# A two-layer graph network on one core: edge products in two partition halves, 78 pulled tiles, one-hots made tile by tile, and the combining product behind the scatters

## The chip, the cores and the metric

The kernel runs on one core of one Trainium2 chip. The metric is the device time of one execution in microseconds (us). The engines are named as the profile names them: PE (TensorE), PEld (its weight loads), DVE (VectorE), ACT (ScalarE), POOL (GpSimd) and SP (SyncE).

## The reference, cut to what matters

There are 3125 nodes with 96 features and 53125 edges, sorted by destination; every edge carries 32 attributes.

```python
h = relu(layernorm(x))                                   # layer 0
x = x + segment_sum(h[src], dst) / deg @ W.T + h @ B.T
h = relu(layernorm(x))                                   # layer 1
msg = relu(h[src] + edge_attr @ We + be)
t = h + segment_sum(msg, dst)
t = relu(t @ W1 + b1) @ W2 + b2
x = x + relu(batch_norm(t))
```

## The kernel before, in words

The edges are cut into 416 tiles of 128 (`TILE`), 8 tiles to a group (`TILES_PER_GROUP`), 52 groups, four to a round. As the edges are sorted, a tile reaches only a short window of destination nodes. The node features of a layer lie in DRAM as a table (`tables[layer]`); POOL fetches the rows of a tile's sources with one indirect DMA for each tile.

**Layer 0** goes in 26 periods of 16 tiles (`PERIOD`). Six tiles of a period are gathered (L434) and scattered by PE with a one-hot of the destination (`scatter_gathered`, L1272). The other ten, a unit, need no gather: PE multiplies one-hots of the source's place and of its block (`lo_onehot`, `key_onehot`, made by DVE at L629 and in part by ACT at L994 and L1004) into counts of sources by destination (`count_pair`, L1318), ACT copies them (L1019), PE multiplies them by the node features held as three bf16 parts (`multiply_blocks`, 25 blocks, L1332), DVE adds the three parts (`dense_sum`, L724), and PE spreads the result over the window (`combine_slots`, L1341). DVE adds both windows into `sums[0]` (L698). A period on PE is: counts of unit u with the multiplies of unit u-1 between them, small products on the side (`AUX_FIRST`), combine of u-1, scatter of u, and at some periods the neighbour product of a chunk of nodes (L1281). Six chunks of nodes are completed on the way; DVE and ACT normalise each and SP writes it to the table of layer 1.

**Layer 1** goes group by group. Of each of the first 50 groups seven tiles are gathered (L483) and the eighth is pulled: DVE makes a one-hot of its sources against all nodes (`make_pull_onehot`, one instruction of 25 x 128 columns, L679), and PE multiplies it by `h1_parts` (25 products, L1233) behind one wide edge product (L1230). The edge products of the gathered tiles are fp32 products over 33 partitions (32 attributes and a row of ones), in two PE instructions each (L1238). They lie in two sets of PSUM banks, used in turn by even and odd groups. Then DVE adds rows and products (L666), and the three parts of the pulled tile (L670), ACT applies the relu (L1103), PE scatters the messages (L1216) and DVE adds the window to `sums[1]`.

The order is written out by hand for each engine. PE in group g does the pulled and edge products of group g+1 and then the scatter of group g:

```python
edge_products(*ahead, is_pulled(ahead[1], last_round), general=False)
scatter_messages(r, k, general=False)
```

DVE in group g does the sums of g, the pull one-hot of g+2, the destination one-hot of g+1, and waits for the scatter of g. POOL issues the gathers in order; a group's rows may be overwritten four groups later, so its wait is `pool.wait_ge(summed, 2 * (group - SLOTS) + 2)`. The dense layers of layer 1 (L1292, L1298) run for each chunk as its sums are complete; the transposes of `h` for them (L1166) stand ahead of the first group.

## Time and profile before

| what | value |
|---|---|
| median of 3 runs | 750.82 us (749.96 to 750.88) |
| the profiled execution | 750.54 us, of which 748.7 us are the span from the first to the last instruction |
| PE, PEld busy | 610.2 us (81%), 490.8 us (66%) |
| DVE busy | 497.7 us (66%) |
| ACT busy | 239.7 us (32%) |
| POOL busy | 515.4 us (69%) |
| mean granted PE clock | 0.899 of full speed |

Busy times are shares of the whole span. All times of rows are counted from the span's start.

### The profile page before, as it was taken

Reading aid. Unit: us, or ns where it says so; the run is one execution under the profiler, and the core shown is the slowest. Engines: PE = TensorE matmul, PEld = TensorE weight load, DVE = VectorE, ACT = ScalarE, POOL = GpSimd, SP = SyncE. Lnnn points to the kernel's source line nnn. Section 1 sums busy time; section 2 is a strip of 40 time slices with the busy share of each in tenths; the row PEclk is TensorE's granted clock in tenths of the full one; section 3 lists DMA queues with packets and bytes.
Section 4 is the critical chain, followed back from the end, with each engine's and each line's share of the span. In section 5 each row is a group of like instructions: output and inputs, shape, how many; then the busy total and the mean of one; then the engine's idle time right before and its main releaser. Section 6 shows DMA issues by size and latency. Waiting matters only on the chain.

```text
span 748.7 us, 12433 instructions
## 1 busy us (share of the span) xinstructions
PE 610.2 (81%) x4413; PEld 490.8 (66%) x4413; DVE 497.7 (66%) x795; ACT 239.7 (32%) x506; POOL 515.4 (69%) x541
## 2 busy tenths in 40 slices
PE   0059889787878539999899999998999989898954
PEld 0048778686767527788676767776667768676743
DVE  7868777787887435777677556667655676666223
ACT  3477767585867321111111111111111111111112
POOL 8477777777771067777777777777777777777740
PEclk9999989999999859999899999998989989989655
DMA  5411121121220012332232222232322222322212
GB/s 144 93 34 40 41 54 38 41 53 41 54 50 9 9 41 62 69 72 60 62 70 62 62 61 61 61 65 60 69 61 60 61 62 61 70 62 61 47 24 65
DMA packets 40850, 42.48 MB, mean 57 GB/s; under 512 B 23791, under 2 KB 30547, under 8 KB 40795
## 3 DMA queue, kind: packets, MB, share of 16 engines
q0 software_dynamic: 16704, 25.69, 17.2%
q1 hardware_dynamic: 15692, 11.62, 6.0%
q10 hardware_dynamic: 8399, 4.47, 2.3%
q8 instruction: 31, 0.51, 0.3%
q14 instruction: 24, 0.20, 0.1%
HBM read 38.14 MB, written 3.60 MB: 56 GB/s over the span
## 4 chain that ended last, share of the span: by engine, by line
POOL 46%; issue 17%; DVE 15%; PE 14%; ACT 2%; DVEq 1%; DMA 1%; POOLq 0%; SPq 0%; ACTq 0%
POOL rows L483 46%; DVE onehot_space L629 7%; PE psum L1332 5%; PE psum L1272 3%; PE psum L1318 2%; DVE lo_onehot L629 1%; PE psum L1341 1%; DVE dense_sum L724 1%; PE psum L1281 1%; DVE x_mid L829 1%; PE psum L1411 1%; PE psum L1205 1%; DVE h2T_space L703 1%; DVE sums L698 1%; DVE block_stats L502 1%
## 5 line engine op out<-in xcount | busy, mean ns | idle before, releaser
L483 POOL DMA_INDIRECT rows<-feature_table,src_idx x366 | 346.1, 946 | 147.8 <-issue 110.9
L434 POOL DMA_INDIRECT rows<-feature_table,src_idx x156 | 153.0, 981 | 57.0 <-issue 56.7
L1233 PE MATMUL psum<-h_parts,onehot_space 125*128 125x288 bf16 x1250 | 192.0, 320 | 0.0
L1233 PEld LDWEIGHTS psum<-h_parts,onehot_space 125*128 125x128 f16 x1250 | 131.7, 109 | 67.4 <-issue 22.5
L1103 ACT ACTIVATE message<-message 128x480 f32<-128x480 f32 x104 | 54.2, 523 | 377.1 <-DVE message L666 375.6
L679 DVE TENSOR_TENSOR onehot_space<-pulled_src,psum 125x3200 f16<-125x3200 int32 x50 | 173.8, 3478 | 0.0
L666 DVE TENSOR_TENSOR message<-rows,psum 128x480 f32<-128x480 f32 x104 | 48.0, 503 | 147.9 <-DMA rows<-feature_table,src_idx 126.8
L1332 PE MATMUL psum<-h_parts_space,countsT 125*120 125x291 bf16 x650 | 106.9, 297 | 0.6 <-DVE sums L698 0.6
L1238 PE MATMUL psum<-w_edge_wide,edges 33*128 33x96 f32 x732 | 95.7, 281 | 0.0
L1238 PEld LDWEIGHTS psum<-w_edge_wide,edges 33*128 33x128 f32 x732 | 87.1, 191 | 13.1 <-issue 13.1
L1216 PE MATMUL psum<-onehot,message 128*96 128x76 f32 x832 | 86.0, 259 | 9.7 <-ACT message L1103 9.6
L1318 PE MATMUL psum<-onehot_space,lo_onehot 128*128 128x300 f16 x260 | 58.2, 308 | 41.9 <-ACT countsT L1019 22.5
L1332 PEld LDWEIGHTS psum<-h_parts_space,countsT 125*120 125x120 f16 x650 | 87.1, 139 | 5.9 <-issue 0.7
L629 DVE TENSOR_TENSOR onehot_space<-psum,key 128x1500 f16<-128x1500 f32 x52 | 88.9, 1710 | 1.7 <-issue 1.7
L1019 ACT CAST countsT<-psum 125x600 f16<-125x600 f32 x130 | 85.2, 656 | 13.0 <-PE psum L1318 12.8
L1216 PEld LDWEIGHTS psum<-onehot,message 128*96 128x96 f32 x832 | 78.2, 172 | 15.2 <-ACT message L1103 10.8
L1230 PE MATMUL psum<-w_edge_wide,edges 33*128 33x288 f32 x100 | 41.8, 502 | 30.8 <-DVE onehot_space L679 26.7
L1318 PEld LDWEIGHTS psum<-onehot_space,lo_onehot 128*128 128x128 f16 x260 | 25.0, 105 | 50.8 <-ACT countsT L1019 26.5
L698 DVE TENSOR_TENSOR sums<-sums,psum 96x76 f32 (+2 forms) x104 | 23.7, 228 | 50.5 <-PE psum L1216 25.3
L994 ACT ACTIVATE lo_distance<-constants_sb,lo 128x128 f16<-128x128 f32 x130 | 52.8, 409 | 7.3 <-issue 7.3
L1230 PEld LDWEIGHTS psum<-w_edge_wide,edges 33*128 33x128 f32 x100 | 16.1, 201 | 38.2 <-DVE onehot_space L679 20.4
L629 DVE TENSOR_TENSOR onehot<-psum,dst_rel 128x608 f32<-128x608 f32 x52 | 40.7, 783 | 0.0
(109 smaller groups left out, 408.0 us busy)
## 6 DMA issues: line engine op xcount, KB each, us to landing
rows<-feature_table,src_idx POOLq DMA_INDIRECT x522, 2.5
edges<-edge_attr SPq DMA_DIRECT2D x52, 128.0 KB, 2.4
pulled_src<-pulled_sources ACTq DMA_DIRECT2D x52, 62.5 KB
feature_table<-h SPq DMA_DIRECT2D x6, 210.0 KB
x_sb<-x SPq DMA_DIRECT2D x3, 210.0 KB
out<-x_mid SPq DMA_DIRECT2D x3, 210.0 KB
feature_table<-h SPq DMA_DIRECT2D x4, 126.0 KB
feature_table<-h SPq DMA_DIRECT2D x2, 168.0 KB
```

The costliest lines, as they stand in the source:

```text
L434: nc.gpsimd.indirect_dma_start(out=rows[:, u % SLOTS, j, 0:FEAT], out_offset=None, in_=tables[0], in_offset=bass.IndirectOffsetOnAxis(ap=s ...
L483: nc.gpsimd.indirect_dma_start(out=rows[:, k, j, 0:FEAT], out_offset=None, in_=tables[1], in_offset=bass.IndirectOffsetOnAxis(ap=src_idx[: ...
L629: return nc.vector.tensor_tensor(made, numbers.rearrange("p (o n) -> p o n", o=1).to_broadcast(shape), of_edge.rearrange("p (t o) -> p t o ...
L679: nc.vector.tensor_tensor(pull_onehot[:, k % 2], pulled_src[:, k, :].rearrange("p (o e) -> p o e", o=1).to_broadcast(shape), own_nodes_ps. ...
L1019: nc.scalar.copy(countsT[:, u % 2, :, 2 * pair:2 * pair + 2, :].rearrange("p b t n -> p t b n"), pair_ps[n % 2].rearrange("p t (b n) -> p ...
L1103: nc.scalar.activation(message[:, tiles], message[:, tiles], ACT.Relu).then_inc(message_ready, 1)
L1216: last = nc.tensor.matmul(window_ps[here][0:width], lhs(j), onehot[made][:, j, :], start=(j == 0), stop=(j == TILES_PER_GROUP - 1))
L1230: nc.tensor.matmul(pulled_rows, edges[:, k % EDGE_SLOTS, PULLED * TILE:], w_edge_wide[:], start=True, stop=False)
L1233: nc.tensor.matmul(pulled_rows, pull_onehot[:, k % 2, b, :], h1_parts[:, b].rearrange("s i f -> s (i f)"), start=False, stop=(b == BLOCKS ...
L1238: last = nc.tensor.matmul(edge_ps[parity][half][:, j - tiles.start], edges[:, k % EDGE_SLOTS, j * TILE:(j + 1) * TILE], w_edge_sb, start=T ...
L1318: last = nc.tensor.matmul(psum[:, 1 + 2 * (n % 2) + t % 2, 0:KEYS], lo_onehot[:, u % 2, t, :], key_onehot[:, u % 2, t, :], start=True, sto ...
L1332: last = nc.tensor.matmul(dense_ps, countsT[:, u % 2, b].rearrange("p t n -> p (t n)"), h_parts[:, b].rearrange("s i f -> s (i f)"), start ...
```

## The change

Layer 1: the pulled tiles go from 50 to 78, two of each even group and one of each odd group, made ready in batches of three tiles (384 edges). Gathers in layer 1 go from 366 to 338. The pull one-hots are made block by block, 25 DVE tensor_scalar instructions for each batch, fp16 in SBUF to fp16 in SBUF against one number of each partition; ahead of them one instruction centres the batch's sources and turns them to fp16. Thirteen blocks are made in an even group, twelve in an odd one. The edge attributes lie in two halves, tiles 0 to 3 from partition 0 and tiles 4 to 7 from partition 64, each loaded by a DMA of its own, and PE's edge products alternate between the halves and between two PSUM banks. There is one set of these banks instead of two, so the edge products of group g+1 wait for the sums of group g. The wide product is gone: the pulled tiles' edge products are added onto their pulled rows. The loops over rounds are written out. Loads of the sources of pulled tiles grow from 62.5 KB a group to 192 KB a batch.

Layer 0: the key one-hots are made by ten tensor_scalar instructions of 300 columns a period, again fp16 in SBUF, instead of two of 1500 columns against PSUM; ACT makes four of the ten `lo_onehot` tiles instead of five, DVE six. The scatter comes ahead of the combine, and multiplies run one pair of counts later. DVE's order follows. The transposes of chunks 0 to 3 for layer 1 move into layer 0's periods, those of chunks 4 and 5 behind the first four groups of layer 1. In the last period the 25 one-hots of the first batch are put between DVE's steps. The one-hots, counts and `sums[0]` share one piece of SBUF.

The diff, cut to its core:

```diff
-PULLED = TILES_PER_GROUP - 1
-LAST_PULLED = 1
+PULLED = (2, 1)
+PULLED_BANKS = ((3, 4), (6,))
+BATCH = sum(PULLED)
+N_BATCHES = N_GROUPS // 2
+BATCH_EDGES = BATCH * TILE
 EDGE_SLOTS = 2
-MESSAGE_TILES = (range(0, 5), range(5, TILES_PER_GROUP))
+HALF_GROUP = TILES_PER_GROUP // 2
+EDGE_ROWS = (0, TILE // 2)
...
+EARLY_TURNED = [c for c in range(N_CHUNKS) if CHUNK_PERIODS[c] + 3 < PERIODS]
+for c in EARLY_TURNED:
+    for half in range(2):
+        AUX_LAST[CHUNK_PERIODS[c] + 2 + half].append(("turned1", c, half))
+LATE_TURNED = [(c, half) for c in range(len(EARLY_TURNED), N_CHUNKS) for half in range(2)]
...
+        edges = sb("edges", [EDGE_ROWS[1] + EDGE_FEAT + 1, EDGE_SLOTS, HALF_GROUP * TILE])
...
+        edge_ps = [psum[:, 1 + half, 0:HALF_GROUP * FEAT].rearrange("p (t f) -> p t f", f=FEAT) for half in range(2)]
...
                     dve.wait_ge(counted, PAIRS * (u - 1))
-                if half == 1:
-                    compare(lo_onehot[:, u % 2, tiles], numbers_ps[:, 0:TILE], lo[:, first + tiles.start:first + tiles.stop])
-                compare(key_onehot[:, u % 2, tiles], numbers_ps, key[:, first + tiles.start:first + tiles.stop]
-                        ).then_inc(key_onehot_ready, 1)
+                compare(lo_onehot[:, u % 2, places], numbers_ps[:, 0:TILE],
+                        lo[:, first + places.start:first + places.stop])
+                for j in range(tiles.start, tiles.stop):
+                    last = nc.vector.tensor_scalar(key_onehot[:, u % 2, j], key_numbers[:],
+                                                   key[:, first + j:first + j + 1], None, ALU.is_equal)
+                last.then_inc(key_onehot_ready, 1)
...
+            def add_edge_terms(group, slot, tiles, rows_before):
+                dve.wait_ge(gathered[1][slot], rows_before + 16 * tiles)
+                dve.wait_ge(edge_terms, 2 * group + 2)
                 for half in range(2):
-                    here = slice(MESSAGE_TILES[half].start, min(MESSAGE_TILES[half].stop, tiles))
-                    added = nc.vector.tensor_tensor(message[:, here], rows[:, k, here, 0:FEAT],
-                                                    edge_ps[parity][half][:, 0:here.stop - here.start], ALU.add)
-                    if half == 1 and pulled:
-                        added = nc.vector.tensor_reduce(message[:, PULLED],
-                                                        pulled_ps[parity].rearrange("e i f -> e f i"), AX, ALU.add)
+                    here = slice(half * HALF_GROUP, min((half + 1) * HALF_GROUP, tiles))
+                    added = nc.vector.tensor_tensor(message[:, here], rows[:, slot, here, 0:FEAT],
+                                                    edge_ps[half][:, 0:here.stop - here.start], ALU.add)
+                    if half == 1 and tiles < TILES_PER_GROUP:
+                        banks = PULLED_BANKS[0] if tiles == TILES_PER_GROUP - 2 else PULLED_BANKS[1]
+                        added = nc.vector.tensor_reduce(
+                            message[:, tiles:], psum[:, banks[0]:banks[-1] + 1, 0:3 * FEAT].rearrange(
+                                "p t (i f) -> p t f i", i=3), AX, ALU.add)
...
+            def centre_sources(batch):
+                dve.wait_ge(pulled_src_loaded[batch % 2], (batch // 2 + 1) * 16)
+                nc.vector.tensor_scalar(centred_src[:, batch % 2], pulled_src[:, batch % 2], -float(CENTRE), None,
+                                        ALU.add).then_inc(sources_centred, 1)
+            def pull_onehots_of(batch, blocks):
+                if blocks.start == 0:
+                    centre_sources(batch)
+                    dve.wait_ge(sources_centred, batch + 1)
+                    if batch > 1:
+                        dve.wait_ge(pulled, BATCH * (batch - 1))
+                    if batch == 0:
+                        dve.wait_ge(counted, PAIRS * PERIODS)
+                for b in blocks:
+                    last = nc.vector.tensor_scalar(pull_onehot[batch % 2][:, b], centred_src[:, batch % 2],
+                                                   own_centred[0:PARTS, b:b + 1], None, ALU.is_equal)
+                if blocks.stop == BLOCKS:
+                    last.then_inc(pull_onehots, 1)
...
             def add_gathered(u):
                 start = tile_start(u * PERIOD + UNIT)
-                if u > 0:
-                    dve.wait_ge(dense_added, u)
+                if u > 1:
+                    dve.wait_ge(dense_added, units_before(u))
                 dve.wait_ge(scattered[0], u + 1)
                 add_window(0, start, window_ps[0][:, 0:GATHERED_WINDOW]).then_inc(gathered_added, 1)
...
             def add_dense(u):
                 start = tile_start(u * PERIOD)
-                if u > 0:
-                    dve.wait_ge(gathered_added, u)
+                dve.wait_ge(gathered_added, gathered_before(u))
                 dve.wait_ge(combined, u + 1)
...
                 use_aux(AUX_FIRST[u])
                 if u > 0:
                     reduce_unit(u - 1)
+                if u == PERIODS - 1:
+                    add_dense(u - 1)
+                    pull_onehots_of(0, range(FIRST_BLOCKS))
+                    reduce_unit(u)
+                    pull_onehots_of(0, range(FIRST_BLOCKS, BLOCKS))
+                else:
+                    gathered_onehot(u + 1)
+                add_gathered(u)
+                if 0 < u < PERIODS - 1:
                     add_dense(u - 1)
                 if u == PERIODS - 1:
-                    reduce_unit(u)
                     add_dense(u)
                 later_stages(u)
-                if u + 1 < PERIODS:
-                    gathered_onehot(u + 1)
-                add_gathered(u)
...
+            def message_group(group):
                 start = group_start(group)
-                add_edge_terms(r, k, is_pulled(k, last_round), general=False)
-                if not last_round:
-                    make_pull_onehot(*next_group(r, k, 2))
-                if hidden is not None:
-                    add_hidden(hidden)
-                if k < SLOTS - 1 or not last_round:
-                    group_onehot(*next_group(r, k, 1))
+                add_edge_terms(group, group % SLOTS, gathered_tiles(group),
+                               (group // SLOTS) * 16 * gathered_tiles(group))
+                if group + 1 < N_GROUPS:
+                    group_onehot(group + 1)
+                part = mlp_part(group)
+                if part and part[1] == 0:
+                    add_aggregate(part[0])
+                if part and part[1] == 3:
+                    add_hidden(part[0], 0, MLP_BANK)
+                if group > 0 and mlp_part(group - 1) and mlp_part(group - 1)[1] == 3:
+                    add_hidden(mlp_part(group - 1)[0], 1, MLP_BANK)
+                batch = (group + 4) // 2
+                if batch < N_BATCHES:
+                    pull_onehots_of(batch, range(FIRST_BLOCKS, BLOCKS) if group % 2 else range(FIRST_BLOCKS))
                 dve.wait_ge(scattered[1], group + 1)
-                add_window(1, start, window_ps[k % 2])
+                add_window(1, start, window_ps[group % 2])
...
                     act.wait_ge(counted, PAIRS * (u - 1))
-                nc.scalar.activation(lo_onehot[:, u % 2, 0:HALF_UNIT], lo_distance[:], ACT.Relu, bias=1.0, scale=-1.0
...
+            def pull_rows(group):
+                batch = group // 2
+                pe.wait_ge(pull_onehots, batch + 1)
+                if group > 1:
+                    pe.wait_ge(summed, 2 * (group - 1))
+                for i, bank in enumerate(PULLED_BANKS[group % 2]):
+                    tile = i + PULLED[0] * (group % 2)
                     for b in range(BLOCKS):
-                        nc.tensor.matmul(pulled_rows, pull_onehot[:, k % 2, b, :],
-                                         h1_parts[:, b].rearrange("s i f -> s (i f)"),
-                                         start=False, stop=(b == BLOCKS - 1))
-                for half, tiles in enumerate(MESSAGE_TILES):
-                    for j in tiles if not pulled or half == 0 else tiles[:-1]:
-                        last = nc.tensor.matmul(edge_ps[parity][half][:, j - tiles.start],
-                                                edges[:, k % EDGE_SLOTS, j * TILE:(j + 1) * TILE],
-                                                w_edge_sb, start=True, stop=True)
-                last.then_inc(edge_terms, 1)
+                        if group == 0 and i == 0 and b in CHUNK_BOUNDS:
+                            pe.wait_ge(h1_part[2], CHUNK_BOUNDS.index(b) + 1)
+                        last = nc.tensor.matmul(psum[:, bank, 0:3 * FEAT],
+                                                pull_onehot[batch % 2][:, b, tile * TILE:(tile + 1) * TILE],
+                                                h1_parts[:, b].rearrange("s i f -> s (i f)"),
+                                                start=(b == 0), stop=False)
+                    last.then_inc(pulled, 1)
+            def edge_products(slot, loads, tiles):
+                pe.wait_ge(edges_loaded[slot], loads * 32)
+                for j in range(HALF_GROUP):
+                    for half, row in enumerate(EDGE_ROWS):
+                        tile = half * HALF_GROUP + j
+                        if tile < tiles:
+                            products = edge_ps[half][:, j]
+                        else:
+                            banks = PULLED_BANKS[0] if tiles == TILES_PER_GROUP - 2 else PULLED_BANKS[1]
+                            products = psum[:, banks[tile - tiles], 0:FEAT]
+                        last = nc.tensor.matmul(products, edges[row:row + EDGE_FEAT + 1, slot, j * TILE:(j + 1) * TILE],
+                                                w_edge_sb[row:row + EDGE_FEAT + 1], start=(tile < tiles), stop=True)
+                        if j == HALF_GROUP - 1:
+                            last.then_inc(edge_terms, 1)
+            def group_edge_products(group):
+                if group > 0:
+                    pe.wait_ge(summed, 2 * group)
+                edge_products(group % EDGE_SLOTS, group // EDGE_SLOTS + 1, gathered_tiles(group))
...
+            def message_group(group):
+                if group + 1 < N_GROUPS:
+                    pull_rows(group + 1)
+                    group_edge_products(group + 1)
+                scatter_messages(*divmod(group, SLOTS), general=False)
+                if group < len(LATE_TURNED):
+                    if group > 0:
+                        c, half = LATE_TURNED[group - 1]
+                        pe.wait_ge(hT_copied[1], 2 * c + half + 1)
+                    transpose_h(1, *LATE_TURNED[group], MLP_BANK)
+                if mlp_part(group):
+                    mlp_in_one_bank(*mlp_part(group))
...
                     count_pair(u, pair)
-                    if u > 0:
-                        multiply_blocks(u - 1, range(pair * BLOCKS_PER_PAIR, (pair + 1) * BLOCKS_PER_PAIR))
+                    if u > 0 and pair > 0:
+                        multiply_blocks(u - 1, range((pair - 1) * BLOCKS_PER_PAIR, pair * BLOCKS_PER_PAIR))
+                if u > 0:
+                    multiply_blocks(u - 1, range(BLOCKS - BLOCKS_PER_PAIR, BLOCKS))
                 for use in AUX_FIRST[u]:
                     use_aux(use, AUX_USES)
-                if u > 0:
+                if u == PERIODS - 1:
+                    combine_slots(u - 1)
+                    multiply_blocks(u, range(BLOCKS))
+                scatter_gathered(u)
+                if 0 < u < PERIODS - 1:
                     combine_slots(u - 1)
                 if u == PERIODS - 1:
-                    multiply_blocks(u, range(BLOCKS))
                     combine_slots(u)
-                scatter_gathered(u)
                 for use in AUX_LAST[u]:
                     use_aux(use, AUX_USES)
```

## Rows read from the trace of the kernel before

**Rows 1.** The page's chain that ended last, by engine:

```profile
POOL 46%; issue 17%; DVE 15%; PE 14%; ACT 2%; DVEq 1%; DMA 1%; POOLq 0%; SPq 0%; ACTq 0%
```

**Rows 2.** The page's costliest groups; gathers of layer 1 (busy us, mean ns | idle before):

```profile
L483 POOL DMA_INDIRECT rows<-feature_table,src_idx x366 | 346.1, 946 | 147.8 <-issue 110.9
```

**Rows 3.** Timeline of POOL, first and last gather of layer 1 (start, us):

```profile
264.31 0.94 POOL L483 DMA_INDIRECT rows<-feature_table,src_idx  x1 [36.53 <-DMA feature_table<-h]
...
720.74 0.95 POOL L483 DMA_INDIRECT rows<-feature_table,src_idx  x1 [0.31 <-issue]
```

**Rows 4.** Windows view: busy us of PE, PEld, DVE, ACT, POOL, then PEclk:

```profile
264.00:722.00 458.00, 414.32 (x2949) 318.50 (x2949) 288.55 (x327) 62.36 (x126) 346.14 (x366) 0.89 0.28 61
```

**Rows 5.** Timeline of PE, one group of layer 1 at full clock:

```profile
313.14 1.58 PE L1216 MATMUL psum<-onehot,message 128*96 128x76 f32 x16
314.65 0.75 PE L1230 MATMUL psum<-w_edge_wide,edges 33*128 33x288 f32 x2
315.33 3.24 PE L1233 MATMUL psum<-h_parts,onehot_space 125*128 125x288 bf16 x25
318.50 1.80 PE L1238 MATMUL psum<-w_edge_wide,edges 33*128 33x96 f32 x14
320.23 1.58 PE L1216 MATMUL psum<-onehot,message 128*96 128x76 f32 x16
```

**Rows 6.** Groups by line, PE, 264 to 722 us (busy us, mean ns):

```profile
L1292 PE MATMUL psum<-hT,w_sb 96*96 96x250 f32 (+2 forms) x20 | 6.2, 440 | 0.0
L1298 PE MATMUL psum<-h_parts_space,w_sb 96*96 96x250 f32 (+1 forms) x16 | 5.6, 482 | 0.0
L1166 PE MATMUL psum<-constants_sb,h 125*96 125x125 f32 x15 | 3.3, 416 | 11.7 <-ACT hT L974 11.7
```

**Rows 7.** Groups by line and shape, DVE, 264 to 722 us:

```profile
L679 DVE TENSOR_TENSOR onehot_space<-pulled_src,psum 125x3200 f16<-125x3200 int32 x50 | 173.8, 3478 | 0.0
L629 DVE TENSOR_TENSOR onehot<-psum,dst_rel 128x608 f32<-128x608 f32 x51 | 39.9, 783 | 0.0
L666 DVE TENSOR_TENSOR message<-rows,psum 128x480 f32<-128x480 f32 x51 | 33.4, 655 | 141.5 <-DMA rows<-feature_table,src_idx 120.4 <-PE psum L1238 17.0 <-issue 4.1
L670 DVE TENSOR_REDUCE message<-psum 128x96 f32<-128x288 f32 x50 | 22.5, 451 | 0.0
```

**Rows 8.** Timeline, DVE's tensor_scalar with both operands in SBUF, and what follows:

```profile
10.35 0.17 DVE L549 TENSOR_SCALAR starts_diag<-tile_max 104x4 f32<-104x4 f32 x1
10.42 0.58 DVE L550 TENSOR_TENSOR starts_diag<-constants_sb,tile_min 104x416 f32<-104x416 f32 x1
...
160.35 0.26 DVE L721 TENSOR_SCALAR combine<-constants_sb,slot_starts 120x92 f32<-120x92 f32 x1
160.52 0.46 DVE L724 TENSOR_REDUCE dense_sum<-psum 120x97 f32<-120x291 f32 x1
```

**Rows 9.** Timeline, a gather beside a DVE instruction with two inputs in SBUF:

```profile
34.16 2.66 DVE L703 TENSOR_TENSOR h2T_space<-h,h_parts_space 125x2400 f32<-125x2400 f32 x1
35.23 2.41 POOL L434 DMA_INDIRECT rows<-feature_table,src_idx  x1 [0.31 <-issue]
```

**Rows 10.** Timeline, a tensor_scalar that starts inside a gather:

```profile
167.34 0.95 POOL L434 DMA_INDIRECT rows<-feature_table,src_idx  x1 [0.30 <-issue]
...
167.94 0.36 DVE L721 TENSOR_SCALAR combine<-constants_sb,slot_starts 120x92 f32<-120x92 f32 x1
```

**Rows 11.** Waits by line (us in total, times, longest):

```profile
PE psum L1341 <- DVE dense_sum L724: 17.3, 26, 1.3
```

**Rows 12.** Timeline, the combine of a period and the sum behind it:

```profile
161.04 0.41 PE L1341 MATMUL psum<-combine,dense_sum 120*97 120x92 f32 x2 [0.62 <-DVE dense_sum L724]
...
161.65 0.25 DVE L698 TENSOR_TENSOR sums<-sums,psum 97x92 f32 x1 [0.67 <-PE psum L1341]
```

**Rows 13.** Groups by line and shape, DVE, 45 to 254 us; key one-hots:

```profile
L629 DVE TENSOR_TENSOR onehot_space<-psum,key 128x1500 f16<-128x1500 f32 x49 | 83.8, 1710 | 0.0
```

**Rows 14.** Timeline of PE, the scatter of the last period of layer 0:

```profile
253.57 1.17 PE L1272 MATMUL psum<-onehot,rows 128*97 128x60 f32 x12
```

More of the change, by code:

```diff
@@ L32 @@
 HALF_UNIT = UNIT // 2
+SCALAR_TILES = 4
 PAIRS = UNIT // 2
@@ L68 @@
 N_CHUNKS = len(CHUNKS)
-STARTS = [0] + sorted(set(CHUNK_COMPLETE[:-1]))
-SPANS = [(r0, r1, [c for c in range(N_CHUNKS) if CHUNK_COMPLETE[c] == r0])
-         for r0, r1 in zip(STARTS, STARTS[1:] + [ROUNDS])]
 AUX_FIRST = [[] for _ in range(PERIODS)]
@@ L108, in chunk_blocks, with gathered_tiles, mlp_part @@
     return slice(CHUNKS[c].start, CHUNKS[c].stop)
-def is_pulled(k, last_round):
-    return not last_round or k <= LAST_PULLED
-def next_group(r, k, ahead):
-    return (r, k + ahead) if k + ahead < SLOTS else (r + 1, k + ahead - SLOTS)
-def mlp_stages(chunks, k):
-    return [(c, stage) for i, c in enumerate(chunks) for stage in range(2) if 2 * i + stage == k]
+def gathered_tiles(group):
+    return TILES_PER_GROUP - PULLED[group % 2]
+def mlp_part(group):
+    r, k = divmod(group, SLOTS)
+    return (CHUNK_COMPLETE.index(r), k) if r in CHUNK_COMPLETE else None
 def chunk_nodes(c):
@@ L371, in _, with load_edges @@
         def _(sp):
+            def load_edges(group):
+                slot = group % EDGE_SLOTS
+                for half, row in enumerate(EDGE_ROWS):
+                    sp.dma_start(edges[row:row + EDGE_FEAT, slot, :], edge_attr[group, half]
+                                 ).then_inc(edges_loaded[slot], 16)
             for c in range(N_CHUNKS):
@@ L408, in _ @@
             pool.wait_ge(gate_passed[1], 1)
-            nc.gpsimd.memset(edges[EDGE_FEAT:, :, :], 1.0).then_inc(sums_cleared, 1)
+            for row in EDGE_ROWS:
+                last = nc.gpsimd.memset(edges[row + EDGE_FEAT:row + EDGE_FEAT + 1, :, :], 1.0)
+            last.then_inc(sums_cleared, 1)
             for layer in range(2):
                 pool.wait_ge(sums_cleared, layer + 1)
-                nc.gpsimd.memset(sums[layer][:], 0.0).then_inc(sums_cleared, 1)
+                nc.gpsimd.memset(sums[layer], 0.0).then_inc(sums_cleared, 1)
             def gather_group(layer, r, k, tiles=TILES_PER_GROUP):
@@ L480, in _ @@
                         pool.wait_ge(summed, 2 * (group - SLOTS) + 2)
-                    for j in range(PULLED if is_pulled(k, r == ROUNDS - 1) else TILES_PER_GROUP):
+                    for j in range(gathered_tiles(group)):
                         tile = group * TILES_PER_GROUP + j
@@ L889, in run_layer @@
                             add_aggregate(c)
-                            add_hidden(c)
+                            for half in range(2):
+                                add_hidden(c, half, LAST_MM2_BANKS[half])
                 elif layer == 0:
@@ L1059, in _ @@
                 for c in range(N_CHUNKS):
-                    copy_transposed(0, c)
+                    for half in range(2):
+                        copy_transposed(0, c, half, AUX)
                 for c in range(N_CHUNKS):
@@ L1245, in scatter_messages @@
                 if general:
-                    edge_products(r, k, pulled=False, general=True)
-                later = {MESSAGE_TILES[1].start: (message_ready, 2 * group + 2)}
+                    edge_products(k % EDGE_SLOTS, r * (SLOTS // EDGE_SLOTS) + k // EDGE_SLOTS + 1, TILES_PER_GROUP)
+                later = {HALF_GROUP: (message_ready, 2 * group + 2)}
                 if not general:
@@ L1362, in _ @@
             for layer in range(2):
-                if layer == 1:
-                    for c in range(N_CHUNKS):
-                        transpose_h(1, c)
-                    pe.wait_ge(hT_copied, 4 * N_CHUNKS)
                 with pe.If(odd):
```

352 lines of the change are left out of this document (166 added, 186 removed).

## The prediction

> **What bounds the kernel now.** I read first the chain by engine, to see who carries the end [rows 1]: POOL has 46% and "issue" another 17%. The groups by cost show why [rows 2]: 366 gathers of layer 1 at 0.946 us, and of their 147.8 us of idle time ahead 110.9 are "issue", so POOL waits for nobody there (36.5 of the rest stand ahead of the first). The timeline gives the stretch [rows 3]: first gather at 264.31, last at 720.74, a pitch of (720.74 - 264.31)/365 = 1.2505 us, 0.946 of it busy. The windows view shows the other engines with room [rows 4]: in 458 us PE is busy 414, DVE 289. A group of PE at full clock starts every 320.23 - 313.14 = 7.09 us [rows 5], seven gathers take 8.75. So layer 1 is as long as its gathers. Layer 0 is not: a small wait of PE recurs in every period, for the sums of the dense products, 26 times and 17.3 us in total [rows 11]. After the last gather come 748.7 - 721.7 = 27.0 us.
>
> **Layer 1, POOL.** 338 gathers at 1.2505 are 422.7 us against 457.7 for 366: 35.0 off, if POOL stays the bound and its pitch holds. POOL does the gathers of two groups, 13, in 16.26 us; the next two steps test PE and DVE against that.
>
> **Layer 1, PE, for two groups** [rows 5]. A pulled tile is 318.50 - 315.33 = 3.17, three are 9.51. Edge products are 320.23 - 318.50 = 1.73 for 14 instructions, 0.124 each; 16 tiles in two instructions are 32, 3.96 if the halves take turns, 1.98 if they run side by side. Two scatters are 314.65 - 313.14 = 1.51 each, 3.02. Dense products, 6.2 + 5.6, and the late transposes, some 2 of the 3.3 [rows 6], are 13.8 us, 0.5 for each of 26 pairs. In sum 15.0 to 17.0. The trace has no products at two partition offsets, so both ends stay; I take the middle, 16.0, as nothing in the rows is nearer to either. It is 0.26 under POOL, so POOL goes on as the bound by a thin margin; at the upper end PE is it: 17.0 x 26 = 442 us. The wide product's 0.68 goes in both.
>
> The new wait, edge products of g+1 for the sums of g, has the scatter of g queued behind it on PE, and behind that DVE's window sum. The pulls of g+1, up to 6.3 us, stand ahead of it and hide the sums (twice 0.3 to 0.7). POOL has four groups of rows as lead; its wait on `summed` lets through what is late by less than two groups. I cost this at nothing; if the cover goes, the wait is one sum a group, 0.65 [rows 7], and falls into the PE-bound case. On SP the source loads become bigger and rarer and each group's edges two loads; both are issued a group or more ahead, so nothing.
>
> **Layer 1, DVE, for two groups** [rows 7]. It loses two one-hots of 3.478. Sums, two at about 0.55 and 0.35 for the pulled ones beside 0.655 and 0.451 for the rows shown, window sums, destination one-hots (2 x 0.783) and centring come to some 5.6 us; 25 tensor_scalars at q each come on top. No row shows q (384 columns, fp16). The nearest: 4 columns at a pitch of 10.42 - 10.35 = 0.07, 92 columns at 160.52 - 160.35 = 0.17 [rows 8]. Their slope, 0.10/88, carried to 384 columns gives 0.50; the lower end is 0.07, all overhead. Two-byte operands should fall between; I take the middle, 0.29. DVE then needs 5.6 + 25 x 0.29 = 12.9, under 16.26; it becomes the bound above q = (16.26 - 5.6)/25 = 0.43.
>
> The Trainium skill (VectorE: DVE Perf Modes, The perf-mode tier table) has tensor_scalar on 16-bit SBUF operands four times as fast as one element a cycle, and tensor_tensor with PSUM not. By it q would be an estimated 0.2 and DVE's two groups 10.6 us, and the forecast would stay, as POOL would still be longer.
>
> **POOL beside the new one-hots.** This speaks against the change. A gather that started inside a DVE instruction with two inputs in SBUF ended with it: 2.41 us for 0.95 [rows 9]. The one-hots of before read PSUM on one side; the new ones have every operand in SBUF. In the other direction a tensor_scalar that met a gather took 0.36 for 0.26 [rows 10]. So a collision is possible; its price lies between nothing and the rest of one short instruction, 0.29. One-hots fill 25 x 0.29 = 7.25 of 16.26 us, 45%: 152 of 338 gathers meet one. At 0.29 each it is 44 us, at nothing 0. I take 0.06 each, 9 us, nearer to the lower end, because the gather that [rows 10] show beside a tensor_scalar still took 0.95.
>
> The Trainium skill (SBUF — State Buffer, Who interferes with whom) calls the ports that DVE shares with GpSimd an exclusive lock, under which GpSimd's descriptor generation starves; the 2.41 us row agrees, and by a lock held for one instruction each time the price is the upper end, the sum 718 + 35 = 753.
>
> **Layer 0.** The combine of u-1 now stands behind the scatter, so the 17.3 us for the dense sum go [rows 11]. What is late next: the multiply of u waits until DVE has added the combine of u-1. That runs 161.04 to 161.90 [rows 12], 0.86; less the combine's own part and the two count pairs that now stand ahead, about 0.25 in each of 26 periods, +6.5. Eight transposes of chunks 0 to 3 come in, 38 PE instructions at about 0.11, +4.2; ahead of layer 1 they go, from a place where PE waited for nothing that POOL needs. In the last period 12 one-hots (3.5 us) stand ahead of the add of the scatter, behind which the last table chunk waits; scatter 1.17 [rows 14] and combine cover some 1.8: +1.7. The key one-hots cost DVE two at 1.710 [rows 13] and now ten of 300 columns, by the same middle 0.24 each: 2.4 for 3.4, half a lo_onehot tile comes from ACT; DVE's relief is worth perhaps -1. The sum is -17.3 + 6.5 + 4.2 + 1.7 - 1 = -6, so the first gather of layer 1 moves from 264.3 to 258.3. Ends: 245 if nothing new is late, 270 if DVE and not the wait set the period. The gathers of layer 0 are in no term, since POOL is idle for 36.5 us ahead of layer 1's first [rows 3].
>
> **Tail.** 27.0 becomes 26 (25 to 27): one of the two halves of a dense product now runs on the way.
>
> **Sum.** 258.3 + 422.7 + 9 + 26 = 716.0 of span; the profiled execution stands 750.54 - 748.7 = 1.8 above its span: 717.8, **718 us**. That execution is 0.3 us below the median of the runs, 750.82, which changes nothing. A measurement of this kernel tells about 0.2%, 1.5 us, from no change.
>
> **The rivals.**
> (C) The halves don't run side by side, so that part of the change doesn't do what it says: PE-bound, 258.3 + 442 + 26 + 1.8 = 728. For it: each product has a weight load of its own, 32 for two groups as before for 16 tiles, and PEld is already busy 318 of 458 us [rows 4]. Against: half the price suffices to stay under POOL. A clock under full speed (mean 0.89 [rows 4]) works in its favour.
> (D) Layer 0 only trades one wait for another and loses: first gather at 270, 270 + 422.7 + 9 + 26 + 1.8 = 730.
> (A) Slower: gathers are locked out for whole runs of one-hots, not for one. The gaps of 25 back-to-back instructions would be too short to enter. A run of 12 or 13 lasts 3.6 us, of which a gather that meets its start loses some 3.0; 52 groups, 156 us. Layer 0, with 2 runs a period, holds its own gathers too, which then end behind the products: +25. 718 - 9 + 156 + 25 = 890. It decides from a hold of (750.5 - 708.8)/52 = 0.80 us a group. For it: the 2.41 us row [rows 9]. Against: that was one long instruction.
> (B) Slower: the one-hots go a column a cycle, q = 0.50. DVE needs 5.6 + 12.5 = 18.1 for two groups, 471 us; in layer 0 ten keys at 0.41 are 4.1 for 3.4, first gather near 276. 276 + 471 + 26 + 1.8 = 775. For it: the slope of the float rows [rows 8]; against: half the bytes.
>
> **How the numbers follow.** Forecast 0.54, C 0.16, D 0.10, A 0.10, B 0.05; 0.05 is left, split 0.01 faster, 0.02 same, 0.02 slower. Faster 0.54 + 0.16 + 0.10 + 0.01 = 0.81, same 0.02, slower 0.10 + 0.05 + 0.02 = 0.17. The low end has layer 0 at 245, no contention, a tail of 25: 718 - 13 - 9 - 1 = 695. The high end takes in C and D, and D with contention three times as dear (+18), 748. Outside are A, B and the last of the contention's range.
>
> **What would show it.** Right: 338 gathers with a pitch of 1.25 to 1.30 and their idle time still "issue"; PE's two groups in 16 us or less; one-hots of 384 columns near 0.3 us; no wait of L1341's successor for the dense sum; first gather of layer 1 near 258; 26 us behind the last. C shows edge products at 0.124 each and gathers waiting for sums; D a wait of the multiplies for the added window and a first gather at 264 or later; A gathers of 2 us and more beside one-hots; B one-hots of 0.4 us and DVE without idle time. Wrong altogether if gathers at 0.95 wait for someone for over 30 us in layer 1.

## The result: slower by 0.9%, all of it and more lost in layer 0

The changed kernel takes 756.73 us (median of 4, 756.01 to 759.54), the kernel before 750.76 in the same comparison: ratio 1.0089, 95% interval 1.0062 to 1.0116. The prediction said 718 with a range of 695 to 748. The profiled execution of the changed kernel took 759.54 us, 2.8 above the median, with a span of 757.7; the parts below are of that span.

First the chain by engine on the page of the changed kernel, against [rows 1]:

```profile
POOL 43%; PE 21%; issue 17%; DVE 9%; ACT 5%; DVEq 2%; DMA 2%; ACTq 1%; SPq 0%; POOLq 0%
```

PE's share has grown from 14% to 21%, ACT's from 2% to 5%. Layer 1 is still POOL's, as its group by cost and its first and last gather on the timeline show, against [rows 2, 3]:

```profile
L507 POOL DMA_INDIRECT rows<-feature_table,src_idx x338 | 331.4, 980 | 149.8 <-issue 102.7
```

```profile
300.29 1.01 POOL L507 DMA_INDIRECT rows<-feature_table,src_idx  x1 [47.14 <-DMA feature_table<-h]
...
733.39 0.94 POOL L507 DMA_INDIRECT rows<-feature_table,src_idx  x1 [0.30 <-issue]
```

The 338 gathers take 434.0 us, where 366 took 457.4; the pitch is (733.39 - 300.29)/337 = 1.285 us. Behind the last one 23.4 us follow instead of 27.0. Layer 1 and the tail thus gain 27 us. But the first gather starts at 300.29 instead of 264.31: layer 0 loses 36.0 us. Counted from one landmark to the next (PE's first count product of periods 1 and 25, and the first gather), these are 3.8 us up to period 1 (49.12 before, 52.92 after), 27.4 in periods 1 to 24 (192.53 and 219.90) and 4.8 behind them (22.66 and 27.47).

PE's waits from 52 to 290 us say what came (total us, times, longest), first the changed kernel, then the one row of before (49 to 264 us) that answers to its first line:

```profile
PE psum L1395 <- ACT shared L1052: 24.6, 17, 3.0
PE psum L1409 <- DVE shared L733: 10.9, 18, 1.1
PE psum L1326 <- DVEq L916: 7.0, 5, 1.8
PE psum L1418 <- DVE dense_sum L759: 1.6, 5, 0.6
```

```profile
PE psum L1318 <- ACT countsT L1019: 10.8, 8, 2.3
```

The wait for the dense sums (L1418) is nearly gone, 17.3 [rows 11] to 1.6, and the wait of the multiplies (L1409) for the added window has come, 10.9. Both were forecast. The wait of the count products (L1395) for ACT's copies was not: 10.8 became 24.6. Period 8 shows how it comes about. The changed kernel's timeline:

```profile
109.32 0.68 PE L1395 MATMUL psum<-shared 128*128 128x300 f16 x4
...
110.35 0.25 DVE L733 TENSOR_TENSOR shared<-shared,psum 97x92 f32 x1 [0.63 <-DVE shared L733]
110.56 0.19 DVE L536 RECIPROCAL rstd<-rstd 125x5 f32<-125x5 f32 x1
...
110.98 1.54 ACT L1000 ACTIVATE h<-x_mid,neg_mean_rstd,rstd 125x96 f32<-125x96 f32 x4 [2.19 <-DVE neg_mean_rstd L537]
...
112.61 0.59 ACT L1069 CAST h_parts<-h 125x480 bf16<-125x480 f32 x1
...
113.11 0.65 ACT L1052 CAST shared<-psum 125x600 f16<-125x600 f32 x1
...
113.81 0.68 PE L1395 MATMUL psum<-shared 128*128 128x300 f16 x2 [2.25 <-ACT shared L1052]
114.29 1.43 PE L1409 MATMUL psum<-h_parts_space,shared 125*120 125x291 bf16 x5
```

and the same period before:

```profile
104.34 0.25 DVE L698 TENSOR_TENSOR sums<-sums,psum 97x92 f32 x1 [0.67 <-PE psum L1341]
...
104.97 1.54 ACT L966 ACTIVATE h<-x_mid,neg_mean_rstd,rstd 125x96 f32<-125x96 f32 x4
104.97 0.42 PE L1318 MATMUL psum<-onehot_space,lo_onehot 128*128 128x300 f16 x2
...
107.09 0.65 ACT L1019 CAST countsT<-psum 125x600 f16<-125x600 f32 x1
...
107.80 0.43 PE L1318 MATMUL psum<-onehot_space,lo_onehot 128*128 128x300 f16 x2 [0.88 <-ACT countsT L1019]
108.07 0.80 PE L1332 MATMUL psum<-h_parts_space,countsT 125*120 125x291 bf16 x5
```

In ACT's program the steps for a finished chunk (L1000, L1069) stand ahead of the copies of the next counts (L1052). They wait for DVE's normalising, which stands behind the window sums. Before, the combine came first, its window was added at 104.34, and ACT began its chunk step when PE began to count. Now the window sums follow the scatter and the combine one after the other, and ACT begins 1.66 us later than PE. The program gives the count products two pairs of banks, so the third pair waits for the first copy: 2.25 us of idle PE instead of 0.88. Behind it five multiplies take 1.43 us instead of 0.80: the granted clock from 114.29 to 119.00 is 0.50, its lower level, and its mean over the period (109.32 to 121.72) is 0.72, over that of before (104.97 to 112.45) 1.00.

### The profile page after: what moved, and what is told of

The parts are those of the page before. It is cut to its first block, busy times and chain, and to the rows that moved or that the text cites. A ratio compares the mean times of both kernels' runs of the same rounds, so it can differ in the third digit from the quotient of the medians.

```text
span 757.7 us, 14161 instructions
## 1 busy us (share of the span) xinstructions
PE 619.1 (82%) x5113; PEld 511.5 (68%) x5113; DVE 475.7 (63%) x1655; ACT 229.6 (30%) x480; POOL 502.7 (66%) x514
## 4 chain that ended last, share of the span: by engine, by line
POOL 43%; PE 21%; issue 17%; DVE 9%; ACT 5%; DVEq 2%; DMA 2%; ACTq 1%; SPq 0%; POOLq 0%
POOL rows L507 43%; PE psum L1409 11%; PE psum L1395 4%; PE psum L1317 3%; ACT shared L1052 2%; ACT h L1000 2%; DVE shared L733 1%; DVEq L728 1%; DVE block_stats L526 1%; PE psum L1326 1%; DVE x_mid L873 1%; DMA x_sb<-x 1%; PE psum L1481 1%; PE psum L1232 1%; DVE h2T_space L724 1%
## 5 line engine op out<-in xcount | busy, mean ns | idle before, releaser
L1259 PE MATMUL psum<-h_parts,shared 125*128 125x288 bf16 x1950 | 260.2, 295 | 2.0 <-issue 2.0
L1259 PEld LDWEIGHTS psum<-h_parts,shared 125*128 125x128 f16 x1950 | 196.7, 101 | 60.6 <-issue 6.0
L715 DVE TENSOR_SCALAR shared<-centred_src,constants_sb 125x384 f16<-125x384 f16 x650 | 159.5, 318 | 1.1 <-PE psum L1259 0.2
L1139 ACT ACTIVATE message<-message 128x384 f32<-128x384 f32 x104 | 54.4, 523 | 322.4 <-DVE message L688 306.3
L1409 PE MATMUL psum<-h_parts_space,shared 125*120 125x291 bf16 x650 | 114.1, 319 | 11.1 <-DVE shared L733 10.9
L1409 PEld LDWEIGHTS psum<-h_parts_space,shared 125*120 125x120 f16 x650 | 94.1, 151 | 23.3 <-issue 11.2
L1395 PE MATMUL psum<-shared 128*128 128x300 f16 x260 | 59.5, 332 | 59.6 <-ACT shared L1052 40.2
L1052 ACT CAST shared<-psum 125x600 f16<-125x600 f32 x130 | 85.2, 656 | 23.1 <-PE psum L1395 23.1
L1276 PE MATMUL psum<-w_edge_sb,edges 33*128 33x96 f32 x832 | 61.1, 288 | 28.8 <-DVE message L693 28.8
L1395 PEld LDWEIGHTS psum<-shared 128*128 128x128 f16 x260 | 25.8, 108 | 73.5 <-ACT shared L1052 47.3
L671 DVE TENSOR_SCALAR shared<-key_numbers,key 128x300 f16<-128x300 f16 x260 | 60.1, 297 | 0.0
```

Of the source, the lines that this page charges most:

```text
L671: last = nc.vector.tensor_scalar(key_onehot[:, u % 2, j], key_numbers[:], key[:, first + j:first + j + 1], None, ALU.is_equal)
L715: last = nc.vector.tensor_scalar(pull_onehot[batch % 2][:, b], centred_src[:, batch % 2], own_centred[0:PARTS, b:b + 1], None, ALU.is_equal)
L1052: nc.scalar.copy(countsT[:, u % 2, :, 2 * pair:2 * pair + 2, :].rearrange("p b t n -> p t b n"), pair_ps[n % 2].rearrange("p t (b n) -> p ...
L1139: nc.scalar.activation(message[:, tiles], message[:, tiles], ACT.Relu).then_inc(message_ready, 1)
L1259: last = nc.tensor.matmul(psum[:, bank, 0:3 * FEAT], pull_onehot[batch % 2][:, b, tile * TILE:(tile + 1) * TILE], h1_parts[:, b].rearrange ...
L1276: last = nc.tensor.matmul(products, edges[row:row + EDGE_FEAT + 1, slot, j * TILE:(j + 1) * TILE], w_edge_sb[row:row + EDGE_FEAT + 1], sta ...
```

## The experiments

Theory 1 is that chain: late sums, late chunk steps on ACT, late copies, idle PE, and a halved clock behind the idle time. Theory 2 blames the eight transposes, theory 3 the new one-hots and what they collide with. Ratios are to the kernel before, in runs on the same chip. That kernel's own median went from 749.98 to 751.81 between these sets of runs, so a difference in us between two of the other kernels is good to some 2 us.

**e1, the old order of layer 0.** PE:

```diff
+if u > 0: combine_slots(u - 1)
 ...
 scatter_gathered(u)
-if 0 < u < PERIODS - 1: combine_slots(u - 1)
```

with the multiplies and DVE's order as before, too.

> Layer 0's order as before (combine ahead of the scatter, multiplies behind their own pair, sums of the dense products ahead of the normalising steps); the transposes and the new one-hots stay. Theory 1, the order: the late combine makes the sums, the neighbour product and the normalising late, ACT has these ahead of its count copies, PE idles for the copies and its clock is halved behind each such idle stretch. Then the first gather of layer 1 comes at 270 to 280 instead of 300, PE's wait for count copies falls from 24.6 us to 10 to 14, and the time is 728 to 738. Theory 2, the eight transposes in layer 0 are the cause: the time stays over 750. Theory 3, the new one-hots collide with gathers and copies: over 750 as well.

730.95 us, 0.9726 (0.9678 to 0.9774). The first gather comes at 272.1, PE's wait for copies in periods 1 to 24 is 8.1, less than the 10 to 14 expected. Theory 1 stands; 2 and 3 fall as the main cause, since transposes and one-hots are all still there.

**e2, all transposes behind layer 1's first twelve groups.**

```diff
-EARLY_TURNED = [c for c in range(N_CHUNKS) if CHUNK_PERIODS[c] + 3 < PERIODS]
+EARLY_TURNED = []
```

> All twelve transposes for layer 1 behind its first twelve groups, none in layer 0; all else as in the changed kernel. Theory 1: only the 4.2 us of the transposes themselves and a little of ACT's time go, 749 to 754. Theory 2: 725 to 735. Theory 3: 756.

757.37 us, 1.0063 (1.0032 to 1.0094). The first gather comes 4.8 us earlier, at 295.5, but the time is not better than the changed kernel's: the gathers take 437.3 us from first to last where the changed kernel's take 434.0, as the first of them was held for 5.13 us (last section). So the number that theory 1 had for this run was missed, and the time is nearer to theory 3's. Theory 2 falls again, and PE's wait for copies from 52 to 290 us is still 23.9; against theory 3 it is e1 that speaks.

**e3, the two source loads later** on ACT:

```diff
-for batch in range(2):
-    load_pulled_sources(batch)
 act.wait_ge(sources_ready, 1)
...
 for i in range(3):
     round_part(i)
+for batch in range(2):
+    load_pulled_sources(batch)
```

> ACT issues the two source loads of 187.5 KB behind its rounding of the features instead of ahead of everything. If DVE's idle 3.96 us in its first period, in which it waits for nothing that the program names, come from these loads, the idle time falls under 1 us and the time is 752 to 754; if not, it stays at 756 to 757.

752.76 us, 1.0023 (0.9997 to 1.0049). The stretch of DVE that it is about, in the changed kernel's timeline:

```profile
31.11 1.13 DVE L671 TENSOR_SCALAR shared<-key_numbers,key 128x300 f16<-128x300 f16 x5
...
36.19 0.82 DVE L652 TENSOR_TENSOR shared<-psum,lo 128x640 f16<-128x640 f32 x1 [3.96 <-issue]
```

DVE stands for 3.96 us without a wait of the program; with the loads later it stands 1.03, a little over the 1 us expected. Period 1 then begins at 49.82 instead of 52.92: 3.1 of the 3.8 us lost up to it. That DVE waited for its instructions is possible, as one transfer of an instruction queue lies in that stretch, but it is not shown.

**e4, e1 to e3 together**, and the last 12 one-hots of the first batch behind the last chunk's features:

```diff
 reduce_unit(u)
-pull_onehots_of(0, range(FIRST_BLOCKS, BLOCKS))
...
+pull_onehots_of(0, range(FIRST_BLOCKS, BLOCKS))
 pull_onehots_of(1, range(BLOCKS))
```

> Old order of layer 0, all transposes late, loads late, and the last 12 of the 25 one-hots made behind the last chunk's features instead of ahead of the sums. Layer 1 as changed. Theory 1: the first gather comes at 260 to 266, the gathers take 434 us as in the changed kernel, 23.5 us follow, the time is 720 to 727, under that of the kernel before. Theory 3: the first gather comes after 275 and the time is 735 or more.

721.92 us, 0.9618 (0.9591 to 0.9646): first gather 263.1, gathers 432.1, 23.4 behind them. Why these 12 are in the way, in the changed kernel's timeline:

```profile
286.92 2.83 DVE L715 TENSOR_SCALAR shared<-centred_src,constants_sb 125x384 f16<-125x384 f16 x12
...
289.67 0.61 DVE L733 TENSOR_TENSOR shared<-shared,psum 97x60 f32 x2
...
291.35 1.55 PE L1326 MATMUL psum<-w_neigh_sb,shared 97*125 97x97 f32 x6 [3.65 <-DVEq L916]
```

The sums of the last period wait behind them, and the neighbour product of the last chunk, PE's last step ahead of the table, behind the sums. From PE's first count product of period 25 to the first gather it is 22.7 us in e4 and 24.9 in e1.

**e5, the changed kernel with one move on ACT.** Everything else, the combine behind the scatter too, stays.

```diff
 lo_distances(u + 1, pair)
+if pair == 1 and u > 0:
+    later_stages(u - 1)
...
-later_stages(u)
-for step in range(PERIODS, PERIODS + 3):
+for step in range(PERIODS - 1, PERIODS + 3):
```

> The changed kernel, but ACT does its steps for finished chunks (deviations, normalising, rounding) behind the first two count copies of the next period, not ahead of them. Theory 1 in its narrow form, ACT's order is the link between late sums and idle PE: PE's wait for count copies in layer 0 falls to half or less of what it is in the changed kernel, the first gather of layer 1 comes at 280 to 288 instead of 300, the time is 737 to 746. Theory 1 in its wide form, the sums in series behind the combine cost the time wherever ACT stands: 750 to 757.

726.75 us, 0.9685 (0.9656 to 0.9714), 30 us under the changed kernel and 10 under the range of the narrow form; the first gather comes at 265.8, also ahead of its range. Period 8 now:

```profile
106.75 0.68 PE L1396 MATMUL psum<-shared 128*128 128x300 f16 x4
107.27 0.66 ACT L1052 CAST shared<-psum 125x600 f16<-125x600 f32 x1 [1.04 <-PE psum L1396]
...
108.97 1.53 ACT L1000 ACTIVATE h<-x_mid,neg_mean_rstd,rstd 125x96 f32<-125x96 f32 x4
...
111.79 0.43 PE L1396 MATMUL psum<-shared 128*128 128x300 f16 x2 [1.01 <-ACT shared L1052]
```

The copy is ahead of the chunk step, PE idles for 1.01 and the period takes 8.3 us instead of 12.4. The count products' wait for copies is 7.2 in all; the multiplies wait 3.3 for copies, too, and 7.3 for the added window.

**e6, work for the idle PE**: products of constants, 16 ahead of the multiplies in the two periods behind a neighbour product, 10 ahead of that product.

```diff
+nc.tensor.matmul(psum[:, bank, 292:384], identity, identity[:, 0:92], start=True, stop=True)
```

> The changed kernel, with products of constants that nothing reads: 16 ahead of the multiplies in the two periods after each neighbour product, 10 ahead of the neighbour product. They keep PE at work where it idled, and add 1 to 2 us of work at each of 15 places. If the halved clock behind the idle stretches carries most of the loss, the periods that ran at a mean granted clock of 0.58 to 0.86 run at 0.95 or more and the time falls to 738 to 750 in spite of the added work. If the wait itself carries it, the time is 757 to 772.

757.01 us, 1.0105 (1.0071 to 1.0139). The clock is 1.00 in every period, but the added products took 49 us of PE where 15 to 30 were meant. By its expectation the time lies at the edge of what the wait alone would give; with that much added work it can't tell the two apart. **e13 and e14** have a half and a quarter:

> As the sixth run with 8 and 4 products of constants instead of 16 and 10 (0.118 us for each of two instructions: 1.9 and 0.9 us a place, 23.5 us in all, where that run added 49). If the halved clock carries the larger part of the 30 us that ACT's order costs, the granted clock of the chunk periods is 0.95 or more, and the time is 735 to 748, as 15 to 20 of the added 23.5 us lie in idle time. If the wait itself carries it, the time is 752 to 760 whatever the clock is.

> As the run above with 4 and 2 products, 11.8 us in all. If the clock carries the larger part: between the changed kernel and the run above, 742 to 753, with the clock partly back. If the wait carries it: 754 to 758.

742.17 us, 0.9864 (0.9845 to 0.9883), and 746.30, 0.9930 (0.9902 to 0.9958), both in the range for the clock. Products that nobody reads, 24.8 us of PE in e13, make the kernel 14.6 us faster. The windows of periods 1 to 24 (length, PE busy, PEld, DVE, ACT, POOL, then granted clock), of the kernel before, the changed kernel, e13 and e5:

```profile
49.12:241.65 192.53, 163.32 (x1296) 146.87 (x1297) 152.67 (x288) 139.95 (x307) 135.68 (x142) 0.96 0.20 42
```

```profile
52.92:272.82 219.90, 178.07 (x1317) 155.15 (x1317) 132.07 (x504) 132.60 (x291) 134.76 (x140) 0.90 0.15 37
```

```profile
52.25:258.13 205.88, 179.54 (x1485) 161.45 (x1485) 131.66 (x504) 130.63 (x291) 136.04 (x141) 1.00 0.17 40
```

```profile
53.20:241.96 188.76, 163.19 (x1317) 145.92 (x1317) 131.14 (x504) 130.41 (x291) 136.41 (x140) 0.98 0.20 43
```

e13 has all the work of the changed kernel in the same order and more, and is 14.0 us shorter at a clock of 1.00 for 0.90: at least that much of the loss went with the clock. The changed kernel's row and e5's have the same 1317 products. Of the 31.1 us between them, 14.9 are PE's busy time (178.07 and 163.19), which the lower clock stretches, and 16.3 its idle time (41.8 and 25.6).

**e7, e4 with the scatter ahead of the combine on PE**, DVE adding the dense window first, as before.

```diff
-if u > 0: combine_slots(u - 1)
 ...
 scatter_gathered(u)
+if 0 < u < PERIODS - 1: combine_slots(u - 1)
```

> The fourth run's kernel, with the scatter ahead of the combine on PE as in the change, but DVE's order as before: sum of the dense products, their window, the steps of finished chunks, and the scatter's window last. If it is DVE's order (scatter's window, then dense window, then the chunk steps) that made things late, PE's wait for the dense sums (15.7 us) goes and little comes in its place: 708 to 718. If any combine behind the scatter makes the rest late, 722 to 740.

721.19 us, 0.9605 (0.9568 to 0.9642): neither as good as the first answer nor as bad as the second. The dense wait fell from 15.7 to 1.7, but the multiplies' wait for the window is 7.1, the neighbour product's 10.8.

**e8, the halves in turn**, not alternating, on e4.

```diff
-for j in range(HALF_GROUP):
-    for half, row in enumerate(EDGE_ROWS):
+for half, row in enumerate(EDGE_ROWS):
+    for j in range(HALF_GROUP):
```

> The fourth run's kernel, with the four edge tiles of the lower half first, then those of the upper, instead of alternating. If the overlap of the halves needs the alternation, eight tiles take 1.7 to 2.0 us instead of 1.07, PE's two groups come to 16.8 us against POOL's 16.6, and the time is 722 to 735. If it doesn't, eight tiles stay at 1.1 us and the time at 720 to 724.

722.38 us, 0.9648 (0.9606 to 0.9690), no difference from e4 that is clear of noise. PE in the changed kernel at full clock:

```profile
413.92 6.29 PE L1259 MATMUL psum<-h_parts,shared 125*128 125x288 bf16 x50
420.14 1.14 PE L1276 MATMUL psum<-w_edge_sb,edges 33*128 33x96 f32 x16
421.20 1.58 PE L1243 MATMUL psum<-onehot,message 128*96 128x76 f32 x16
422.62 0.60 PE L1333 MATMUL psum<-hT,w_sb 96*96 96x250 f32 x2
```

and in e8:

```profile
405.89 1.66 PE L1273 MATMUL psum<-w_edge_sb,edges 33*128 33x96 f32 x16
407.47 1.58 PE L1240 MATMUL psum<-onehot,message 128*96 128x76 f32 x16
```

From one group's start to the next, eight tiles take 1.06 us alternating and 1.58 in turn. At the 0.124 an instruction of [rows 5] they would take 1.98, so the alternation gives more than half of the gain, and some is left without it; why is open. The Trainium skill (TensorEngine Tiling (Array Packing), Key Properties) has different tiles work in parallel; the 1.06 us agree. It is worth nothing here: behind the first, the gathers wait for nobody but "issue" in e4 and in e8.

**e9 to e12, ACT's move with each order.** e9: the changed kernel's own order with e3's loads and e4's one-hots; e10: e4; e11: e7; e12: the kernel before.

> The changed kernel with its own order of layer 0, and three edits: ACT's chunk steps behind two count copies (as in the fifth run), source loads later, the last 12 one-hots of the first batch behind the last chunk's features. From the fifth run (726.8), 3.5 for the loads and 1 to 3 for the one-hots: 720 to 723. If what is left of the loss lies in the series of the two window sums, it will not come under the fourth run's 721.9.

> The fourth run's kernel (old order, 721.9) with ACT's chunk steps behind two count copies. PE still waited 11.4 us for copies there: 713 to 718 if these go, first gather at 255 to 260. If the copies come late only with the change's order, 720 to 723.

> The seventh run's kernel (scatter first, DVE in the old order, 721.2) with ACT's chunk steps behind two count copies. PE waited 12.5 us for copies there: 711 to 717 if these go. The order of the change would then be worth 0 to 4 us against the tenth run.

> The kernel before the change, with that edit of ACT alone. PE waited 10.8 us for copies in its layer 0, and 7 us went in halved clock: 738 to 745 if both go. If ACT's place matters only with the late sums of the change, 749 to 751.

717.71 us (0.9542, 0.9516 to 0.9568), 719.61 (0.9569, 0.9522 to 0.9616), **713.35** (0.9474, 0.9440 to 0.9508) and 754.19 (1.0048, 1.0026 to 1.0070). e11 beats both kernels, the one before by 5.3%; its first gather starts at 259.83. e9 came lower than expected and under e4, level with e10: once ACT was out of the way, the change's order cost no more than the old one. e10 lies between its two answers, and e11 is 6.3 us under it, more than the 0 to 4 expected. e12 went against both of its answers: PE's wait for copies fell from 10.8 to 3.9, but that for the dense sums rose from 17.3 to 21.1 and periods 1 to 24 took 198.1 us for 192.5. PE's idle time there did not grow (29.2 and 27.5 us); its busy time did, from 163.3 to 170.6 for the same 1296 products, at a clock of 0.93 for 0.96. So the move pays 30 us in e5, where the sums are late, and 8 in e11; in e10 it pays nothing that is clear of noise, and in e12 it costs 4. Why the clock fell there is open.

## Why the prediction was wrong

- **Layer 1, POOL: right.** 431.7 us forecast (422.7 and 9 for collisions), 434.0 measured. Nobody but "issue" stands ahead of the gathers behind the first.
- **POOL beside the one-hots: near, in part by luck.** 338 x (0.980 - 0.946) = 11.5 us, 9 taken. In the trace 151 gathers overlap a one-hot (152 taken), with a mean of 1.026 us against 0.944 for the rest: 0.08 each, 0.07 without the one that was held for a whole run, for 0.06 taken. But 0.06 was a choice between 0 and 0.29 on the strength of one row. The gather of [rows 9] did not end with the DVE instruction, as the prediction read it, but 0.82 us behind it (37.64 and 36.82). The Trainium skill (SBUF — State Buffer, Who interferes with whom) has an exclusive lock; by one instruction's length each it would have been 0.24, and the trace gives under a third of that in the mean.
- **One-hots:** 13 in 3.07 us, 0.236 each; 0.29 was taken. DVE was no bound (B fell). The estimate of 0.2 worked out from the Trainium skill (VectorE: DVE Perf Modes, The perf-mode tier table) was a little nearer, 0.04 too low.
- **PE in layer 1: a little better** than its lower end. Two groups take 3 x 3.11 + 2 x 1.06 + 2 x 1.42 + 0.5 = 14.8 us, not 16.0; C fell.
- **Tail:** 23.4 instead of 26.
- **Layer 0: the step that failed.** The forecast was -6 us with ends of 245 and 270 for the first gather; it came at 300.3. The sentence "what is late next" followed the added window to PE's multiplies and stopped there. Of the terms it held, the dense wait gave back 15.7 of 17.3, the new wait cost 10.9 where 6.5 was taken, the transposes 4.0 (e2, from period 1 on) where 4.2 was. With ACT moved (e5) periods 1 to 24 take 188.76 us against 192.53 before, so the sign was right for what the sum held. From period 1 to the first gather it is 212.6 us in e5 and 215.2 before, so 2.6 are gained even then, not 6, and with the later start of period 1 the first gather comes at 265.8. What the sum left out is the other reader of the late sums: DVE's normalising, behind it ACT's chunk steps, and behind these in ACT's order the copies that PE's count products wait for (24.6 us of waiting for 10.8): 31 us in periods 1 to 24, some 15 of them by the lower clock, for which layer 0's sum had no term either. The kernel before showed the place: PE waited there for the same copies, 8 times, 10.8 us. D had the direction of layer 0, but with the wait of the multiplies as its sign and 270 as its price.
- **Two smaller terms:** DVE's 3.96 us in the first period (e3 takes 4.0 off) was not foreseen at all. The last period's stretch lost 4.8 us, but the 12 one-hots in it were sized about rightly at 1.7: moving them took off 1.6 (e5 to e9) and 2.2 (e1 to e4, with the transposes and loads), and most of the rest went with ACT's move (27.5 to 23.9 in e5).

So the gain of layer 1 was real, 27 us with the tail, and layer 0 spent it with 9 more.

## What to carry to other kernels

When a step is put later, follow its result to every reader, and on each reader's engine to whatever is queued behind it in order: here ACT was idle 70% of the time and still cost 30 us by the order of its steps. Look in the waits of before for an engine that already waits now and then on the queue in question; that is where a delay of 1.7 us grew here. And where the clock fell behind PE's idle stretches, they cost about twice their length: 16.3 us of idle time and 14.9 of slower products.

## What the runs showed that was not expected

A gather is now and then held for most of a run of one-hots, as rival A had it for every group. In the changed kernel once:

```profile
311.85 1.04 POOL L507 DMA_INDIRECT rows<-feature_table,src_idx  x1 [0.30 <-issue]
312.11 3.15 DVE L715 TENSOR_SCALAR shared<-centred_src,constants_sb 125x384 f16<-125x384 f16 x13
313.19 1.04 POOL L507 DMA_INDIRECT rows<-feature_table,src_idx  x1 [0.30 <-issue]
...
670.85 3.13 POOL L507 DMA_INDIRECT rows<-feature_table,src_idx  x1 [0.30 <-issue]
671.04 2.83 DVE L715 TENSOR_SCALAR shared<-centred_src,constants_sb 125x384 f16<-125x384 f16 x12
```

The gather at 670.85 ends with the run, those at 311.85 and 313.19 lose 0.10. In e2 it was the first gather, against a run of 24:

```profile
295.48 5.13 POOL L507 DMA_INDIRECT rows<-feature_table,src_idx  x1 [47.20 <-DMA feature_table<-h]
```

It is not spread at random. In the 14 profiles of kernels with these one-hots 18 gathers of layer 1 took over 1.9 us, and each was one of two: the first (8 profiles, 2.0 or 5.1 us) or the 290th (10 profiles, 3.1 to 3.3 us), as in the changed kernel above. What sets these two apart from the others that meet one-hots stays open. The changed kernel's five gathers of 1.29 to 1.47 us are mostly something else: four of them started inside a DVE sum with both inputs in SBUF (L899), as in [rows 9].

And 24.8 us of products that nobody reads made a kernel faster by 14.6 us, at a clock of 1.00 in every period of layer 0 from 1 to 24.
